# The second attention starts on group 0 alone, scales come in three batches, and two values are spread by TensorE

### What is the reference?

```python
x = x + attn_a(layernorm(x))
x = x + ffn(layernorm(x))      # first FFN: 16 experts, top-256 tokens each
x = x + attn_b(layernorm(x))   # linear attention, causal: the change acts here
x = x + ffn(layernorm(x))

# attn_b: H = 16 heads of width 8
q, k, v = split(x @ W_qkv.T)
q, k = (elu(q) + 1) * scale, elu(k) + 1
S_t = sum over m <= t of k_m v_m^T          # running sums along the sequence
out = (q_t S_t) / max(q_t . sum of k_m, 1e-6)
return out @ W_out.T
```

### Which lines change?

- Group 0 alone is added by VectorE, scaled and normalised; GpSimd adds the seven others (before: four, now `range(1, NG)`), so GpSimd's first clearing of `qk` waits for seven adds of its own.
- The scales come in three batches: group 0 with ScalarE's root as before, groups 1 to 3 (`EARLY`) and 4 to 7 (`LATE`) on VectorE alone, by a guess from the bits and three steps of Newton (`scales_alone`). The statistics of groups 4 to 7 are taken between the running sums of group 0, and the late scales after the first running sum of group 1.
- TensorE no longer waits for all adds ahead of its transposes; `project_out` waits for the add of its group. `acc1` moves out of the arena into `tb`.
- Values 0 and 1 of group 0 are spread by a product with a widened weight (`XX`) and copied by ScalarE instead of going through memory; the direct load of value 0 is gone. Loads of group 0 start at value 2.
- Once group 0 is added, TensorE does 13 products of 512 columns of 16-bit tiles into a bank whose content nobody reads (`WARM`).
- Group 0's keys are projected and taken ahead of its queries, ScalarE calls Exp once right after the root, and its normalising of group 2 comes after the copies of the spread values.

```diff
--- before.py
+++ after.py
...
         tie_in = cnt.rearrange("p (s e) -> p s e", e=NE)
         restart = sb("restart", [P, GW], F16)
         above = sb("above", [P, P], F16)
-        acc1 = arena[:, off[0]:off[0] + NT * D].rearrange("p (t w) -> p t w", w=D)
+        acc1 = tbf[:, 0:NT * D].rearrange("p (t w) -> p t w", w=D)
         G16 = carve(NE * CAP // 2).bitcast(F16).rearrange("p (e s) -> p e s", e=NE)
         RX = 8
...
         v_prod, v_kept, state_ready, z_ready = (sem(n) for n in ("v_prod", "v_kept", "state_ready", "z_ready"))
         v_stored, qk_cleared = sem("v_stored"), sem("qk_cleared")
+        v_wide, v_spread = sem("v_wide"), sem("v_spread")
+        BY_PE, WIDE_BANK = 2, (1, 7)
+        WARM = 13
         vr_in = [sem(f"vr_in{i}") for i in range(HD)]
         kv_ready, qk_ready, own_sum, own_ready, edge = (sem(n) for n in ("kv_ready", "qk_ready", "own_sum", "own_ready", "edge"))
         k_even_ready, kv_even_ready = sem("k_even_ready"), sem("kv_even_ready")
         BY_POOL = (2, 4, 6, 7)
+        def vr_loads(n, i):
+            return 16 * (n + 1 - (i < BY_PE))
         def even_slot(i):
...
                                  ).then_inc(x_in[g], 16)
-            def replicate(n, values, i):
+            def replicate(values, i):
                 e = 2 * (i % 4) + i // 4
...
             for n in range(NG):
                 sp.wait_ge(v_kept, n + 1)
-                if n == 0:
-                    replicate(0, vT[:, 0, :], 0)
                 sp.dma_start(vd[n], vT[:, n % 2, :]).then_inc(v_stored, 16)
                 sp.wait_ge(v_stored, 16 * (n + 1))
-                for i in range(1 if n == 0 else 0, HD):
+                for i in range(BY_PE if n == 0 else 0, HD):
                     if n >= 1:
                         sp.wait_ge(state_ready, (n - 1) * HD + i + 1)
-                    replicate(n, vd[n], i)
+                    replicate(vd[n], i)
             feed(1)
...
                 pool.wait_ge(zeroed, 16 * NG)
-                pool.wait_ge(shift_ready, 2 * f + 1)
+                pool.wait_ge(shift_ready, 3 * f + 1)
                 pool.tensor_copy(ident16, ident[:, :]).then_inc(ident16_ready, 1)
                 for j in range(POOL_TILES):
...
                 if f:
                     return
-                for g in range(1, NG, 2):
+                for g in range(1, NG):
                     t = slice(g * TPG, (g + 1) * TPG)
                     pool.wait_ge(x_in[g], ACC_LOADED)
...
                 r = n % 2
                 if n == 0:
-                    pool.wait_ge(x_ready, HALF_NG)
-                    pool.wait_ge(x_ready_pool, HALF_NG)
+                    pool.wait_ge(x_ready_pool, NG - 1)
                     pool.memset(qk, 0.0).then_inc(qk_cleared, 1)
                 elif r == 0:
...
                         j = i + 2
-                        pool.wait_ge(vr_in[j], 16 * (n + 1))
+                        pool.wait_ge(vr_in[j], vr_loads(n, j))
                         pool.wait_ge(k_even_ready, n + 1)
                         pool.tensor_tensor(kv_even[:, even_slot(j), :], VR[:, j, 0::2], k_even[:, r, :], ALU.mult
...
             nc.scalar.activation(Zm[:, :], Rm[:, :], ACT.Square, accum_out=nrm[:, 0:1]).then_inc(nw_sq, 1)
-            def root(run):
+            def root(run, tiles=slice(0, NT)):
                 act.wait_ge(vp_ready, run + 1)
-                nc.scalar.activation(s_rt, s_vp, ACT.Sqrt).then_inc(root_ready, 1)
+                nc.scalar.activation(s_rt[:, tiles], s_vp[:, tiles], ACT.Sqrt).then_inc(root_ready, 1)
             def keep_xT(run, n, g):
...
                     nc.scalar.activation(tb[:, j, 0:D], xs[:, j, :], ACT.Identity, scale=s_r[:, j:j + 1], bias=s_d[:, j:j + 1]
                                          ).then_inc(tab_normed, 1)
-                act.wait_ge(shift_ready, 2 * f + 1)
+                act.wait_ge(shift_ready, 3 * f + 1)
                 act.wait_ge(zeroed, 16 * NG)
                 for j in range(POOL_TILES, POOL_TILES + EARLY_TILES):
...
                     act.wait_ge(consts, 5)
                     nc.scalar.activation(WV.rearrange("p (e h) -> p e h", e=HD), wqkv[:, 2, :].rearrange("p (h e) -> p e h", h=NH), ACT.Copy)
+                    for i in range(BY_PE):
+                        e = 2 * (i % 4) + i // 4
+                        nc.scalar.activation(XX[:, i, :].rearrange("p (h a) -> p h a", a=HD),
+                                             wqkv[:, 2, :].rearrange("p (h e) -> p h e", e=HD)[:, :, e:e + 1].to_broadcast([P, NH, HD]), ACT.Copy)
                     nc.scalar.activation(spread_heads.rearrange("p (e h) -> p e h", e=HD),
                                          sel[:, 0:1, 0:NH].to_broadcast([P, HD, NH]), ACT.Copy).then_inc(wv_ready, 1)
...
             feed(0)
-            root(2)
+            root(2, slice(0, TPG))
+            nc.scalar.activation(nrm[:, 3:4], ident[:, 0:1], ACT.Exp)
             def norm(n):
-                if n >= 2:
-                    act.wait_ge(transposed, NG + n - 1)
+                act.wait_ge(shift_ready, 2 if n < NK else 3)
+                act.wait_ge(transposed, NG + n - 1)
                 for t in range(TPG):
                     j = n * TPG + t
...
                                                 scale=s_r[:, j:j + 1], bias=s_d[:, j:j + 1])
                 last.then_inc(normed, 1)
-            act.wait_ge(shift_ready, 2)
             def exp_min(prod, bank, ex, ready, neg, exped, n):
...
             keep_v(0)
             for n in range(NG + 1):
-                if n < NG:
+                if n == 0:
+                    exp_min(k_prod, 5, exk, k_ready, k_neg, k_exp, n)
+                    exp_min(q_prod, 6, exq, q_ready, q_neg, q_exp, n)
+                elif n < NG:
                     exp_min(q_prod, 6, exq, q_ready, q_neg, q_exp, n)
                     exp_min(k_prod, 5, exk, k_ready, k_neg, k_exp, n)
-                    if n:
-                        keep_v(n)
+                    keep_v(n)
                 else:
                     nc.scalar.activation(nrm[:, 3:4], ident[:, 0:1], ACT.Sqrt)
-                if n + 2 < NG:
+                if n and n + 2 < NG:
                     norm(n + 2)
                 if n >= 2:
...
                 if n < NG:
                     keep_k_even(n)
+                if n == 0:
+                    for i in range(BY_PE):
+                        act.wait_ge(v_wide, i + 1)
+                        nc.scalar.activation(VR[:, i, :], ps[:, WIDE_BANK[i], :], ACT.Copy).then_inc(v_spread, 1)
+                    norm(2)
                 if n + 1 < NG:
                     keep_normed(n + 1)
...
             def to_xT(m):
                 pe.wait_ge(normed, NORMED[2] + m + 1)
-                pe.wait_ge(x_ready, HALF_NG)
-                pe.wait_ge(x_ready_pool, HALF_NG)
                 if m >= 1:
                     pe.wait_ge(k_ready, m)
...
                     pe.wait_ge(own_ready, m)
                 nc.tensor.matmul(ps[:, 2, :], WV, xT[:, m * GW:(m + 1) * GW], start=True, stop=True).then_inc(v_prod, 1)
+            def spread_values(i):
+                nc.tensor.matmul(ps[:, WIDE_BANK[i], :], XX[:, i, :], xT[:, 0:GW], start=True, stop=True).then_inc(v_wide, 1)
             def sum_own(n):
...
             def project_out(n):
                 pe.wait_ge(rs_ready, n + 1)
+                if n == 0:
+                    pe.wait_ge(x_ready, 1)
+                else:
+                    pe.wait_ge(x_ready_pool, n)
                 nc.tensor.matmul(ps[:, 7, :], ident[:, :], xs[:, n * TPG:(n + 1) * TPG, :].rearrange("p t d -> p (t d)"),
                                  start=True, stop=False, skip_group_check=True)
...
             pe.wait_ge(consts, 5)
             pe.wait_ge(wb_in, 32)
+            pe.wait_ge(x_ready, 1)
+            for i in range(WARM):
+                nc.tensor.matmul(ps[:, 4, :], same[:, :], restart[:, :], start=True, stop=True)
             to_xT(0)
             project_v(0)
+            project_k(0)
             project_q(0)
-            project_k(0)
+            for i in range(BY_PE):
+                spread_values(i)
             for n in range(NG + 2):
                 if n + 1 < NG:
...
                     V.did(nc.vector.bn_stats(bst[:, g * TPG + t, :], xs[:, g * TPG + t, :]))
-            def scales(run, mul, eps):
+            def variances(mul, eps, t):
                 V.settle()
-                V.did(tt(s_d, bst[:, :, 1], bst[:, :, 4], ALU.subtract))
-                V.did(tt(s_w, bst[:, :, 2], bst[:, :, 5], ALU.add))
-                V.step(tt(s_mean, bst[:, :, 1], bst[:, :, 4], ALU.add))
-                V.did(nc.vector.tensor_scalar(s_mean, s_mean, 0.5, None, ALU.mult))
-                V.step(tt(s_d, s_d, s_d, ALU.mult))
-                V.step(nc.vector.scalar_tensor_tensor(s_w, s_d, P / 4.0, s_w, ALU.mult, ALU.add))
-                nc.vector.tensor_scalar(s_vp, s_w, mul / P, eps, ALU.mult, ALU.add).then_inc(vp_ready, 1)
```

(66 more changed lines are left out.)

### What does the profiler show before the change?

One profiled execution on the slowest core, in us unless ns is written; L12 is line 12 of the kernel. 1 busy time (PEld: TensorE's weight loads), 2 busy tenths in 40 slices (PEclk: granted clock), 3 DMA queues, 4 the chain that ended last, 5 costly groups with the idle time before them and its releaser, 6 DMA issues.

```text
span 661.3 us, 8235 instructions
## 1 busy us (share of the span) xinstructions
PE 388.6 (59%) x2258; PEld 274.4 (41%) x2258; DVE 462.2 (70%) x1476; ACT 222.9 (34%) x539; POOL 352.3 (53%) x384
## 2 busy tenths in 40 slices
PE   3887748046332496687006888898943319776630
PEld 3554414034211395567002455555521117765630
DVE  6688999996887653437093989999788885434340
ACT  2576200016662142123005454444267412322200
POOL 6027990002110577888331798988741026887753
PEclk9999788558555599989556587889875558989985
DMA  6790000006013123333834665676160502333321
GB/s 154 302 350 2 0 0 1 0 1 191 1 53 106 41 59 45 47 45 35 195 80 116 171 161 144 169 190 159 40 191 0 159 15 51 50 45 46 45 22 18
DMA packets 57579, 57.84 MB, mean 87 GB/s; under 512 B 6464, under 2 KB 44992, under 8 KB 56256
## 3 DMA queue, kind: packets, MB, share of 16 engines
q1 hardware_dynamic: 42816, 46.79, 24.5%
q0 software_dynamic: 12288, 9.45, 10.4%
q10 hardware_dynamic: 2432, 1.11, 0.7%
HBM read 39.24 MB, written 17.83 MB: 86 GB/s over the span
## 4 chain that ended last, share of the span: by engine, by line
DVE 31%; PE 21%; POOL 16%; issue 14%; DMA 11%; ACT 3%; SPq 1%; DVEq 1%; ACTq 0%; POOLq 0%
DVE arena L1263 12%; POOL acc L544 6%; DMA out<-arena,idx 5%; POOL out L544 4%; DVE arena L1268 3%; DVE tk L1268 3%; POOL tb L606 2%; PE ps L960 2%; PE ps L1129 2%; DVE bst L1275 2%; DMA acc<-arena,idx 2%; POOL arena L531 2%; PE ps L1063 2%; DVE arena L1267 1%; PE ps L1190 1%
## 5 line engine op out<-in xcount | busy, mean ns | idle before, releaser
L531 POOL DMA_INDIRECT arena<-tab,idx x64 | 63.1, 986 | 68.5 <-DVE idx L1267 49.6
L767 ACT ACTIVATE arena<-ps,b 128x256 f32<-128x256 f32 x128 | 50.2, 476 | 134.8 <-PE ps L1129 134.8
L1263 DVE TENSOR_TENSOR arena<-ps,arena 128x256 f32<-128x256 f32 (+1 forms) x74 | 30.9, 427 | 91.9 <-DMA out<-arena,idx 40.9
L1129 PE MATMUL ps<-arena,f1w 128*128 128x256 f32 x256 | 69.9, 422 | 19.4 <-DVE arena L1267 13.8
L606 POOL TENSOR_TENSOR tb<-arena 128x512 f32<-128x512 f32 x64 | 70.5, 1124 | 13.2 <-PE ps L1190 13.1
L1139 PEld LDWEIGHTS ps<-f2w,arena 128*128 128x128 f32 x512 | 64.3, 198 | 4.2 <-issue 2.0
L1139 PE MATMUL ps<-f2w,arena 128*128 128x128 f32 x512 | 64.2, 280 | 1.8 <-DVE arena L1268 1.8
L1129 PEld LDWEIGHTS ps<-arena,f1w 128*128 128x128 f32 x256 | 51.0, 210 | 29.3 <-DVE arena L1267 15.3
L544 POOL DMA_INDIRECT out<-arena,idx x32 | 51.1, 1596 | 22.6 <-DMA out<-arena,idx 12.4
L1263 DVE TENSOR_TENSOR arena<-arena 128x256 f32<-128x256 f32 (+22 forms) x109 | 56.8, 554 | 2.2
L544 POOL DMA_INDIRECT acc<-arena,idx x32 | 50.5, 1580 | 9.8 <-issue 7.9
(11 more groups left out here) (288 smaller groups left out, 999.6 us busy)
## 6 DMA issues: line engine op xcount, KB each, us to landing
arena<-vd SPq DMA_DIRECT2D x63, 256.0 KB, 4.9
tab<-tb SPq DMA_DIRECT2D x8, 640.0 KB, 6.1
f1w<-in_f1T SPq DMA_DIRECT2D x4, 1024.0 KB, 12.0
f2w<-in_f2T SPq DMA_DIRECT2D x4, 1024.0 KB, 13.9
acc<-tb SPq DMA_DIRECT2D x8, 256.0 KB, 19.0
arena<-in_f2b SPq DMA_DIRECT2D x2, 1024.0 KB, 5.7
acc<-xs SPq DMA_DIRECT2D x8, 256.0 KB, 6.1
xs<-acc SPq DMA_DIRECT2D x8, 256.0 KB, 5.5
```

The lines of the kernel that those rows point to most:

```text
L531: pool.indirect_dma_start(out=XE[:, e % RX, h, :], out_offset=None, in_=tab[f], in_offset=bass.IndirectOffsetOnAxis(ap=idx[:, i:i + 1], ax ...
L767: last = nc.scalar.activation(hT[:, e % 2, t, :], ps[:, 2 * (e % 2) + t // 2, (t % 2) * CAP:(t % 2 + 1) * CAP], ACT.Gelu, bias=b1[:, e, t: ...
L1129: last = nc.tensor.matmul(ps[:, 2 * (e % 2) + t // 2, (t % 2) * CAP:(t % 2 + 1) * CAP], f1w[:, e, t * P:(t + 1) * P], xeT[:, e % 2, :], st ...
L1263: return nc.vector.tensor_tensor(o, a, b, op)
```

### What were the times without the change?

| what | value |
|---|---|
| time before, median of 3 runs | 662.01 us (661.01 to 663.97) |
| the profiled execution, its own time | 663.17 us |
| span of the profile | 661.3 us |
| busy: PE / PEld / DVE / ACT / POOL | 59% / 41% / 70% / 34% / 53% |
| chain that ended last, by engine | DVE 31%, PE 21%, POOL 16%, issue 14%, DMA 11%, ACT 3% |

### Did it help?

New time over old: 0.9948, so faster.

The changed kernel takes 658.59 us (median of nine runs, 655.85 to 661.65) beside 661.75 us for the kernel before (nine runs): ratio 0.9948, 95% interval 0.9929 to 0.9967, 3.2 us faster. The forecast was 654.5 us, some 7 us faster. The profiled execution took 658.12 us; its span is 656.1 us, 5.2 us under the span of before, so the two traces show a difference 2 us larger than the medians do.

A forecast was written before the change was run, and what follows sets the result against it. The prediction took a serial chain, with nothing saturated, to set the time where the change acts. 12 us gained less 2 and 3 us given back made 7 us; it named 654.5 us, range 649.5 to 659.0.

The forecast's parts named there:

- the way from group 0's last statistics to its first transpose: From group 0's last statistics at 342.42 to TensorE's transpose: 4.2 us, read in the trace of before and kept after the change.
- The first transpose: TensorE's first transpose, at 346.65 before, was to start near 336.2, 10.4 us earlier.
- a risk that a whole period of 14 us is lost: VectorE's inserted steps and GpSimd's seven adds delay first keys and queries: 669 us; chance of over 0.5% slower 0.05.
- The clock term: 13 products where TensorE had idled may raise the granted clock for the projections: another 1 us.
- The reload: Values 0 and 1 come by TensorE, so value 2 is reloaded first and lands about 1 us sooner.
- the sum over value 2: The sum over value 2 in group 0, at 364.35 before, was to come about 12 us earlier.
- The price of the moved work: Given back on VectorE: about 2 us for statistics of groups 4 to 7, 3 us for late scales.
- late scales: In group 1 on VectorE: 17 dependent steps of 0.19 us, 3 to 3.5 us, counted as 3.
- The sum: Whole kernel: 12 us gained, less 2 and 3 us given back on VectorE, net 7 us.
- The premise that nothing is saturated where the change acts: Where the change acts, no engine or resource is saturated; a serial chain sets the time.

### Why was the prediction right in direction and more than twice too large?

- **Main cause: GpSimd's seven adds, set beside VectorE's scale steps, hold them.** The prediction took 4.2 us for the way from group 0's last statistics to its first transpose; that step failed. It was read in the trace of before, where GpSimd added nothing meanwhile, and the prediction put the effect of the moved adds on it at nothing. After the change this way takes 9.7 us (331.97 to 341.64): GpSimd's adds run back to back, one every 1.23 us, and a dependent step of VectorE that needs 0.15 to 0.19 us ends 0.01 to 0.03 us after the add under way, so it takes up to 1.2. The first transpose was to start 10.4 us earlier; it starts 4.9 us earlier, both counted from group 0's add. With the seven adds left out (the second accumulator of groups 1 to 7 is dropped) it starts 10.2 us earlier than before the change, and the kernel takes 653.21 us, ratio 0.9856 (0.9824 to 0.9889), where the change as it is has 0.9948 (0.9929 to 0.9967). By the medians the adds cost 5.4 us; by the two traces, from group 0's add to the end, 3.6. Both figures include the higher clock that group 0's projections then got.
- **Holding is by whole instructions.** With each add cut into four, the held steps fell from 1.1 to 1.2 us to 0.31 to 0.38 us. The Trainium skill, "SBUF — State Buffer", section "SBUF: two separate sides", says the port pair that VectorE and GpSimd share is an exclusive lock for a whole instruction; the traces agree, with these numbers.
- **Moving the adds back is not enough.** With a wait that starts them after group 0's tiles are normalised, the transpose came 6.1 us behind group 0's add instead of 11.3, and yet the kernel took 658.39 us. VectorE takes the first keys only behind the scales of groups 1 to 3, and these were late now: their statistics waited for the later adds, and the adds then held their scale steps, so the keys came 17.9 us after group 0's add as against 18.2. The prediction named the seven adds only as a risk that a whole period of 14 us is lost, which did not come; its sum had no term for them.
- **The clock term, 1 us for 13 products ahead of the projections, was nothing.** The products ended at 336.08 and the transposes came at 341.64; the granted clock there was 0.50, 1.2 GHz, and a projection took 1.9 to 2.1 us as before. Without the products the kernel took 658.87 us, the same within the intervals. With the adds left out the products ran straight into the transposes, the clock was 1.00, 2.4 GHz, and a projection of group 0 took 1.02 to 1.13 us. Even that is not all gain: group 1's first projection, behind a stretch in which TensorE had little to do, then took 2.04 us, where the changed kernel took 1.13.
- **The reload was right.** Values 0 and 1 of group 0 no longer go through memory, and value 2, the first that still does, is no longer waited for: the wait of GpSimd that its load used to end is now ended by the sum of the keys. Counted from group 0's add, the sum over value 2 came 7.1 us earlier with the adds and 13.4 without; 12 had been expected. Behind the transpose 2.2 us were won in the changed kernel, where 2 had been expected for reload and clock together; as the clock brought nothing, that this came out is luck.
- **The price of the moved work was about right by itself, and smaller beside the adds.** Statistics of groups 4 to 7 and late scales, moved behind the start of the attention, were put at 5 us. The late scales do take 3.5 us of VectorE (369.18 to 372.66), in 19 instructions, where 17 had been counted. In the changed kernel the gain falls from 7.1 us at value 2 to 5.8 at group 1's keys and 4.3 at group 2's: 2.8 us. With the adds left out it falls from 13.4 to 12.1 and 9.7, and to 8.7 at the end: 4.7 us.
- **The sum.** Expected 12 - 5 = 7 us, which gives 655 and not the 654.5 us that was named; the traces show 7.1 - 2.8, with 0.8 won back later, 5.1 us, and the medians 3.2. The 1.9 us between these two lie in the profiled executions, 1.4 us above the median for the kernel before and 0.5 below for the changed one; runs of the changed kernel spread over 5.8 us, and what spreads them is open. So the traces account for about half of the missing gain step by step. The premise that nothing is saturated where the change acts was too broad: in the trace of before the DMA engines were busy 99% of the stretch from 331 to 336 us, loading the sums. It did not spoil this step: with the adds left out the way from group 0's last statistics to its transpose took 4.4 us beside the 4.2 of the forecast.

The warning stood in the trace of before, where VectorE's adds beside GpSimd's took about two and a half times as long as alone:

```profile
333.34 1.26 POOL L569 TENSOR_TENSOR xs<-xs,arena 128x512 f32<-128x512 f32 x1 [0.62 <-DMA arena<-acc]
333.54 1.61 DVE L1263 TENSOR_TENSOR xs<-xs,arena 128x512 f32<-128x512 f32 x1
...
336.67 1.26 POOL L569 TENSOR_TENSOR xs<-xs,arena 128x512 f32<-128x512 f32 x1 [0.40 <-DMA arena<-acc]
336.75 1.73 DVE L1263 TENSOR_TENSOR xs<-xs,arena 128x512 f32<-128x512 f32 x1
...
340.07 0.67 DVE L1263 TENSOR_TENSOR xs<-xs,arena 128x512 f32<-128x512 f32 x1
```

Alone (the last line) such an add takes 0.67 us. The two that start while an add of GpSimd is under way take 1.61 and 1.73, and end 0.55 us after it (334.60 and 337.93).

### What carries over to other kernels?

Before you move work to an idle GpSimd, look what VectorE does at that moment: here most steps of a chain of short dependent steps on SBUF tiles took as long as one of GpSimd's adds, up to 1.2 us instead of 0.2. A held step shows in the trace as a longer VectorE instruction with no idle time ahead of it; the sign is that it ends where a GpSimd instruction ends. Take the price of a step from a stretch in which the other engine does what it will do after the change. In this kernel products that were to raise the clock brought nothing when they ended 5.6 us ahead of the work (granted clock 0.50), and where the work followed at once, the granted clock during it was 1.00.

### What did the runs show of the hardware that was not expected?

- Not every step is held. Beside GpSimd's adds, four statistics took 0.87 us and the reciprocal 0.18, both as they do without the adds; products and sums of two SBUF tiles and steps with a constant as second operand took up to 1.2.
- Beside a memset of GpSimd (0.95 us, it writes only), in the kernel whose adds start only after group 0 is normalised, a step with two tiles took 0.17 us, and the constant step that follows it took 0.70 and ended with the memset. The Trainium skill, "SBUF — State Buffer", section "Who interferes with whom", says that an instruction with two SBUF inputs contends with GpSimd's reads alone; the trace agrees.
- Cut into four, GpSimd's seven adds took 11.58 us in place of 8.59.
